# Score operands stacked by transfers of 48, 32 and 16 partitions, and a causal corner zeroed by GpSimd

**Profile.** The page is one execution under the profiler, slowest core; times in us unless marked ns, Lnnn a source line. Parts: engine busy times, 40 slices in busy tenths (PEclk is TensorE's granted clock), DMA queues, the critical chain, the costliest instruction groups (busy, mean ns, idle before and its releaser), DMA issues. The chain is left out here.

```text
span 10630.5 us, 101592 instructions
## 1 busy us (share of the span) xinstructions
PE 8101.7 (76%) x34228; PEld 3995.5 (38%) x34228; DVE 8122.4 (76%) x12583; ACT 4281.5 (40%) x8183; POOL 3406.1 (32%) x1895
## 2 busy tenths in 40 slices
PE   5778787787867877777777778778777787777877
PEld 2343343433434334343343434334343243432434
DVE  5776968779687696877868778687786967869677
ACT  2424434254342533425335253342534435344342
POOL 0340614315043150422505225151240513406134
PEclk8898988889888898888989889898898988989889
DMA  3020020200202002030020300202011020200202
GB/s 72 1 43 6 4 45 0 48 1 8 41 0 48 1 11 38 0 48 1 17 33 0 49 1 20 29 0 49 1 29 21 0 49 1 36 13 4 45 0 48
DMA packets 249261, 230.18 MB, mean 22 GB/s; under 512 B 24006, under 2 KB 208582, under 8 KB 248534
## 3 DMA queue, kind: packets, MB, share of 16 engines
q1 hardware_dynamic: 248732, 223.49, 12.8%
HBM read 151.60 MB, written 70.25 MB: 21 GB/s over the span
## 5 line engine op out<-in xcount | busy, mean ns | idle before, releaser
L557 POOL TENSOR_TENSOR arena<-arena 128x1024 f32<-128x1024 f32 x1024 | 2409.3, 2354 | 2146.3 <-DVE arena L928 879.0
L696 ACT ACTIVATE PS<-arena,Aneg 128x512 f32<-128x512 f32 x2048 | 1413.6, 691 | 2046.5 <-DVE XNT L968 1079.9
L619 ACT ACTIVATE arena<-PS 128x512 f32<-128x512 f32 (+3 forms) x3072 | 1312.7, 501 | 957.6 <-PE PS L1135 800.7
L836 DVE TENSOR_REDUCE pm<-PS 128x1 f32<-128x512 f32 (+3 forms) x2048 | 1138.7, 584 | 577.4 <-PE PS L1111 396.8
L1230 PE MATMUL PS<-arena,sel 96*128 96x512 bf16 x2048 | 656.8, 404 | 1037.4 <-DVE arena L944 549.5
L1108 PE MATMUL PS<-arena 96*128 96x512 bf16 (+3 forms) x3072 | 1114.5, 380 | 370.6 <-PEq L1325 272.1
L511 POOL TENSOR_TENSOR rstd<-ve,mhalf 128x4 f32<-128x4 f32 x96 | 105.1, 1095 | 3168.6 <-DVE ve L734 3168.6
L1242 PE MATMUL PS<-arena,identf 128*128 128x512 f32 x2048 | 1070.6, 649 | 0.0
L1242 PE MATMUL PS<-XNT,identf 128*128 128x512 f32 x2048 | 970.8, 597 | 0.0
L1132 PE MATMUL PS<-arena 99*128 99x512 bf16 (+3 forms) x3072 | 924.3, 330 | 15.5 <-DMA arena<-arena 15.5
L1070 PE MATMUL PS<-identf,arena 128*128 128x128 f32 x1280 | 268.2, 369 | 778.5 <-POOL arena L527 663.4
(11 more groups left out here) (140 smaller groups left out, 13882.6 us busy)
## 6 DMA issues: line engine op xcount, KB each, us to landing
pieces_scratch<-arena SPq DMA_DIRECT2D x272, 192.0 KB, 2.5
arena<-pieces_scratch SPq DMA_DIRECT2D x102, 512.0 KB
arena<-pieces_scratch SPq DMA_DIRECT2D x204, 128.0 KB
arena<-pieces_scratch SPq DMA_DIRECT2D x102, 256.0 KB
arena<-in_x SPq DMA_DIRECT2D x17, 1024.0 KB, 5.6
U<-in_x SPq DMA_DIRECT2D x17, 1024.0 KB, 5.5
out<-X SPq DMA_DIRECT2D x64, 256.0 KB, 18.0
arena<-arena SPq DMA_DIRECT2D x192, 8.0 KB, 1.9
```

Source lines behind the costliest of these rows:

```text
L557: nc.gpsimd.tensor_tensor(DB[:, n % 2], DTU[:, j, half(th)].unsqueeze(1).to_broadcast([P, SP2, TH]), BB[:, SP2 * sg:SP2 * (sg + 1), :], AL ...
L619: A(PT[:, (s % 2) * HG + hh, 0:w], bank(t_bank(n))[:, 0:w], ACT.Exp, scale=DH ** -0.5)\
L696: A(bank(da_bank(m)), DT[:, j, half(th)], ACT.Exp, scale=Aneg[:, j, SP2 * sg + ss:SP2 * sg + ss + 1]).then_inc(S("dA"), 1)
L836: V_.tensor_reduce(out=dst, in_=bank(u % 3)[:, 0:w], op=ALU.max, axis=AX.X, negate=True).then_inc(S("red"), 1)
```

**Starting point.**

- time, median of 3 (lowest to highest): 10632.09 us (10631.8 to 10632.46)
- the profiled execution: 10632.12 us, span 10630.5 us
- TensorE busy, granted clock: 8101.7 us (76%), 0.888
- VectorE, ScalarE, GpSimd busy: 8122.4 (76%), 4281.5 (40%), 3406.1 (32%) us
- DMA: bytes, mean busy share: 230.18 MB, share 0.0 to 0.3 in the 40 slices

**Computes.**

```python
# x: (16, 1024, 256) float32, 16 batches; per batch, one after the other:
x = x + attn(layernorm(x), Wqkv, Wproj)        # 16 heads of 16
x = x + ffn(layernorm(x), weight, bias)        # quantized to a 6-bit grid
x = x + mamba_and_mlp(layernorm(x), ...)
x = x + ffn(layernorm(x), weight, bias)

def attn(x, Wqkv, Wproj):
    q, k, v = split(x @ Wqkv)                   # heads of 16, rotary on q and k
    scores = einsum('bhqd,bhkd->bhqk', Q, K) / sqrt(16)
    scores = where(causal, scores, finfo.min)
    attn = softmax(scores)
    return einsum('bhqk,bhkd->bhqd', attn, V) @ Wproj
```

**Change tried.** Three things are changed. The scratch is laid out as head, piece, row of the head, so that the pieces of one head lie behind each other (for K in reversed order), and each stack is filled by transfers of 48, 32 and 16 partitions instead of six of 16, with the same bytes and the same rows of up to 2 KB. The pieces are stored by 12 transfers of 64 KB for each quarter of the columns instead of 4 of 192 KB. The mask matmul of the transposed scores is gone: GpSimd sets the corner of the weights to zero after Exp, one `affine_select` of 128 x 4 x 128 for each of the 32 steps of a turn that touch the diagonal, the product with V waits for it and is made one step (four units) later, and PT has three buffers instead of two.

```diff
-Q_ORDER = (0, 0, 1, 1, 0, 2)
-K_ORDER = (0, 1, 0, 1, 2, 0)
-SR = DH * len(Q_ORDER)
+RUNS = ((0, 3), (0, 2), (0, 1)), ((0, 3), (1, 3), (2, 3))
+TERMS = sum(hi - lo for lo, hi in RUNS[0])
+SR = DH * TERMS
...
-        PT = view(20480, 4096).rearrange("p (s t) -> p s t", s=2 * HG)
+        PT = [view(at, 2048).rearrange("p (s t) -> p s t", s=HG) for at in (20480, 22528, 29696)]
...
-        pcd = nc.dram_tensor("pieces_scratch", [2, PIECES, C, T], BF16, kind="Internal").ap()
+        pcd = nc.dram_tensor("pieces_scratch", [2, H, PIECES, DH, T], BF16, kind="Internal").ap()
...
-    pv_at = [STEP_AT + HG * (s + 1) for s in range(NST * NG)]
+    pv_at = [STEP_AT + HG * (s + 2) for s in range(NST * NG)]
...
             cols = slice(tc * 2 * P, (tc + 1) * 2 * P)
             sp.wait_ge(S("p3"), 2 * (tc + 1))
-            for qk in range(2):
-                for c in range(NC):
-                    sp.dma_start(pcd[qk, :, c * P:(c + 1) * P, cols].rearrange("n p t -> p n t"),
-                                 PC[:, qk * NC + c, :, cols]).then_inc(S("pcd"), 16)
+            for c in range(NC):
+                heads = slice(c * H // NC, (c + 1) * H // NC)
+                for n in range(PIECES):
+                    sp.dma_start(pcd[0, heads, n, :, cols], PC[:, c, n, cols]).then_inc(S("pcd"), 16)
+                    sp.dma_start(pcd[1, heads, PIECES - 1 - n, :, cols],
+                                 PC[:, NC + c, n, cols]).then_inc(S("pcd"), 16)
...
         def stack(sp, qk, heads, cols):
-            dst, order = ((QS, Q_ORDER), (KS, K_ORDER))[qk]
-            for n in range(len(order)):
-                sp.dma_start(dst[n * DH:(n + 1) * DH, heads, cols],
-                             pcd[qk, order[n], :, cols].rearrange("(h d) t -> d h t", d=DH)[:, heads, :])\
+            row = 0
+            for lo, hi in RUNS[qk]:
+                n = DH * (hi - lo)
+                sp.dma_start(((QS, KS)[qk])[row:row + n, heads, cols],
+                             pcd[qk, heads, lo:hi, :, cols].rearrange("h n d t -> (n d) h t"))\
                   .then_inc(S("stack"), 16)
+                row += n
...
+            for s in range(NST * NG):                      # GpSimd, ahead of its other work
+                if DIAG_STEP[s]:
+                    corner = PT[s % len(PT)][:, :, 0:P]
+                    pool.wait_ge(S("expd"), HG * (s + 1))
+                    nc.gpsimd.affine_select(out=corner, in_=corner, pattern=[[0, HG], [1, P]],
+                                            compare_op=ALU.is_ge, fill=0.0, base=0, channel_multiplier=-1)\
+                      .then_inc(S("cut"), 1)
...
-                    if s >= 2:
-                        act.wait_ge(S("PV"), s - 1)
-                    A(PT[:, (s % 2) * HG + hh, 0:w], bank(t_bank(n))[:, 0:w], ACT.Exp, scale=DH ** -0.5)\
+                    if s >= len(PT):
+                        act.wait_ge(S("PV"), s - len(PT) + 1)
+                    A(PT[s % len(PT)][:, hh, 0:w], bank(t_bank(n))[:, 0:w], ACT.Exp, scale=DH ** -0.5)\
...
-                    diag = q0 == j * P
-                    ins = MM(bank(t_bank(n))[:, 0:w], KS[0:SR + PIECES, h, tile(j)],
-                             QS[0:SR + PIECES, h, q0:q0 + w], start=True, stop=not diag)
-                    if diag:
-                        ins = MM(bank(t_bank(n))[:, 0:P], identb[:, :], mask2[:, :], start=False, stop=True)
-                    ins.then_inc(S("ST"), 1)
+                    MM(bank(t_bank(n))[:, 0:w], KS[0:SR + PIECES, h, tile(j)],
+                       QS[0:SR + PIECES, h, q0:q0 + w], start=True, stop=True).then_inc(S("ST"), 1)
...
                     pe.wait_ge(S("expd"), HG * (s + 1))
+                    if DIAG_STEP[s]:
+                        pe.wait_ge(S("cut"), sum(DIAG_STEP[:s + 1]))
```

More of the change, by code:

```diff
@@ L96, in build @@
         mask1 = sb("mask1", [P, P], BF16)
-        mask2 = sb("mask2", [P, P], BF16)
         cosT = sb("cosT", [P, NT, DH])
@@ L284, in _ @@
                 nc.vector.tensor_copy(mask1[:, :], mst[:, 0, :])
-                nc.vector.tensor_copy(mask2[:, :], mst[:, 1, :])
                 nc.vector.tensor_copy(sel[:, :, :], stage[0:3 * 2 * DS])
@@ L349, in t_unit @@
             return s, hh, g, qc, j, q0, (qc + 1) * TH - q0
+        DIAG_STEP = [q0 == j * P for _, _, _, _, j, q0, _ in (t_unit(HG * s) for s in range(NST * NG))]
         T6 = -(-(NU - NS1 - LAG) // 6) * 6
@@ L422, in store_pieces @@
             sp.wait_ge(S("p3"), 2 * (tc + 1))
-            for qk in range(2):
-                for c in range(NC):
-                    sp.dma_start(pcd[qk, :, c * P:(c + 1) * P, cols].rearrange("n p t -> p n t"),
-                                 PC[:, qk * NC + c, :, cols]).then_inc(S("pcd"), 16)
-        def stack(sp, qk, heads, cols):
-            dst, order = ((QS, Q_ORDER), (KS, K_ORDER))[qk]
-            for n in range(len(order)):
-                sp.dma_start(dst[n * DH:(n + 1) * DH, heads, cols],
-                             pcd[qk, order[n], :, cols].rearrange("(h d) t -> d h t", d=DH)[:, heads, :])\
+            for c in range(NC):
[4 more added lines that the diff above has]
+                                 PC[:, NC + c, n, cols]).then_inc(S("pcd"), 16)
+        N_PCD = 16 * NC * 2 * PIECES
+        def stack(sp, qk, heads, cols):
+            row = 0
[3 more added lines that the diff above has]
+                             pcd[qk, heads, lo:hi, :, cols].rearrange("h n d t -> (n d) h t"))\
                   .then_inc(S("stack"), 16)
+                row += n
         def ones_rows(sp, heads):
@@ L440, in ones_rows @@
               .then_inc(S("stack"), 16)
-        N_STACK = 2 + 4 * len(Q_ORDER)
+        N_STACK = 2 + 4 * len(RUNS[0])
         LOW, HIGH = slice(0, H // 2), slice(H // 2, H)
@@ L447, in front_transfers @@
             store_pieces(sp, 1)
-            sp.wait_ge(S("pcd"), 16 * 2 * NC * 2)
+            sp.wait_ge(S("pcd"), N_PCD * 2)
             if in_loop:
@@ L454, in front_transfers @@
             store_pieces(sp, 3)
-            sp.wait_ge(S("pcd"), 16 * 2 * NC * NT // 2)
+            sp.wait_ge(S("pcd"), N_PCD * NT // 2)
             stack(sp, 1, LOW, half(1))
@@ L1014, in vector_program @@
             tile_stats(2, NT - 1)
-            dve.wait_ge(S("pcd"), 16 * 2 * NC * NT // 2)
+            dve.wait_ge(S("pcd"), N_PCD * NT // 2)
             quant_half(1, 2, 1)
@@ L1145, in tensor_program @@
                         ins = MM(PS[VW * hh:VW * (hh + 1), 6, TH - w:TH], V[:, j, g * HG + hh, :],
-                                 PT[:, (s % 2) * HG + hh, 0:w], start=j == 0, stop=s == last_of[oc])
+                                 PT[s % len(PT)][:, hh, 0:w], start=j == 0, stop=s == last_of[oc])
                     ins.then_inc(S("PV"), 1)
```

**Outcome.** Run time went down by 1.7%.

| | before | after |
|---|---|---|
| time, median (lowest to highest) | 10631.94 us (10629.89 to 10632.46) | 10451.42 us (10440.87 to 10454.63) |
| the profiled execution's span | 10630.5 us | 10452.9 us |
| ratio, 95% interval | | 0.9829 (0.9812 to 0.9846) |
| TensorE, GpSimd busy | 8101.7, 3406.1 us | 7977.8, 3733.5 us |

The account below looks back on a forecast made before the run. The prediction took the end of each turn to be bound by the queue of stack transfers. Savings of 144 us at turn ends, 12 us ahead of the loop and 56 us in attention made 212 us less: 10420 us, range 10330 to 10520.

Parts of the forecast that it names:

- The kernel is bound by the stack transfers at the end of each turn: End of each turn: 5.5 MB of stack transfers take 48 us; no engine works for 17.9 us before the next turn.
- The rate, forecast as one of 170 GB/s for all of them: Stack transfers: 48, 32 and 16 partitions move about 170 GB/s instead of 114, so 5.5 MB take 32 us, not 48.
- The end of the turn: Stacks end near 789, before the last output rows; next turn starts near 797 to 798, saving 9 us in each turn.
- A start of the stacks some 4 us later: SyncE's queue: eight more store issues of 0.47 us each, and stores spread less evenly, start the stacks some 4 us later.
- 12 us ahead of the loop: Before the loop of turns: the faster stack transfers save some 12 us once.
- The attention loop, 3.5 us a turn: Attention loop: 128 fewer mask matmuls leave 4 to 5 us, less the last corner's wait; net 3.5 us a turn, 56 us.
- the 1 to 1.5 us that were to come back behind the last corner: Attention loop's last step: GpSimd's corner of about 1.15 us is hidden except there, costing 1 to 1.5 us.
- The danger, a corner of 4 us or more: Attention loop: 32 such corners pace its 116 us, some 25 us a turn against 12 saved, 10830 us; slower given 0.05.

**Why the prediction was right, and which of its terms were off.**

The main cause: the stack transfers end each turn, since all engines wait at the barrier for them, and their destination's width and place set their rate. With 48, 32 and 16 partitions instead of 16 each they run faster, and with that one thing undone the kernel took 10645.5 us against 10451.4 us, 194 us. The forecast of 10420 us, within 10330 to 10520, named this cause, and the time came out at 10451 us. Four of its terms were off: the rate, the later start and the time ahead of the loop promised too much, the attention loop too little, and a slip in the sum also pulled it down. These partly cancel, so that the total came nearer than its terms; that part is luck.

- **The kernel is bound by the stack transfers at the end of each turn.** Right. TensorE waited there for 18.1 us a turn before and 12.5 us after, no engine at work for 17.7 and 12.1 us of it, and with the transfers back at 16 partitions for 23.4 us, at 112 to 113 GB/s.
- **The rate, forecast as one of 170 GB/s for all of them.** This term was mis-sized. 16 partitions ran at about 110 GB/s, 32 at 196 to 199, and the 48, which carry half of the bytes, at only 121 to 138. By Q's share of 3.1 MB, at middles of 129, 197 and 110, that is 12.2 + 5.3 + 4.8 = 22.3 us, or 141 GB/s, where 170 would be 18.5 us. For all 5.5 MB it is 39 us instead of 32, so the transfers still ended behind the output rows and the gap stayed at 12.5 us; about 9 us had been forecast. With the same transfers put into other partitions, the 48 rows into 48 to 95, they ran at 216 to 221 GB/s, the gap was 5.6 us, and the kernel took 10360 us.
- By the Trainium skill, "SBUF — State Buffer", section on the DMA port swizzle, partitions 0 to 3 and 32 to 35 lie on one port, and so on, so 48 rows from 0 load four ports twice, and 48 rows from 48 reach twelve. The runs agree on which placement is slow. The 170 GB/s that the forecast worked out from it as an estimate is too high for the slow 48 rows: 129 was measured, and the measurement decides.
- **The end of the turn: last output rows issued at 790.0 us, about 5 us for them to land and clear the barrier, next turn at 797 to 798 us.** The 5 us were right: where the stacks no longer end last, the next turn began 4.6 us after the last output rows' issue. But 790 and 5 are 795, so the forecast's own terms give 12 us a turn and not the 9 it went on with; by this slip the total came out nearer to the measured one.
- **A start of the stacks some 4 us later.** Right in kind, a little too small: 4.9 us a turn, as 12 stores at 0.61 us from one to the next replace four. The forecast had taken 0.47 us for a store, which is what the issue of a stack transfer takes. Cutting the old stores into 12 by itself moved the start by 2.6 us and the gap by 2.4 us, 34 us in all. By the same rule 4.9 us are about 4.5 us, some 70 us a launch that the change gives away; this is worked out, not run. At 16 partitions a transfer and about the same rate, the gap was 5.3 us longer behind the new stores (23.4 us) than behind the old (18.1), which agrees.
- **12 us ahead of the loop.** Wrong: 1 us was won, the first score matmul coming at 151.8 instead of 152.9 us. The width is worth 12.1 us there, but GpSimd's pieces come faster there than SyncE can issue 48 stores, and all but the first part of K was asked for 8.5 us later (111.2 instead of 102.7 us). The late start had been counted for the loop alone.
- **The attention loop, 3.5 us a turn.** Right in kind, too small: 148.1 us fell to 143.1, the mean of 16 turns. The 128 mask matmuls at 0.06 us are 7.7 us of TensorE, most of which came through, as it ran back to back; the 1 to 1.5 us that were to come back behind the last corner were 0.3. With the attention part alone the kernel took 10573 us against 10628; its loop gained 4.9 us, but the gap grew by 1.4 us a turn, in turns with one slow store issue. The third weight buffer and the later product by themselves changed nothing in the launch (ratio 0.9997).
- **The danger, a corner of 4 us or more.** Did not come: 0.64 us each, 32 a turn, with 0.3 us of waiting for it by TensorE in a whole turn. Its price had been put too high as well: 32 corners of 4 us are 128 us, 12 more than the 116 us stretch they were to pace, and not 25.

So the barrier gave 5.6 us a turn instead of 9 and the loop 5.0 instead of 3.5; with 0.5 us elsewhere in the turn that is 11.2 us from one turn to the next, where 12.5 had been forecast. Of the 177.5 us by which the profiled execution is shorter, 176 are these 16 turns, and 1 us lies ahead of the loop.

**What to carry to other kernels.**

Here a DMA share of 1.1 stood beside 110 GB/s and beside 220, and the difference lay at the destination. So where the share is full and the rate is low, look at which partitions a narrow transfer fills, and try the same transfer on others before changing its size. Count what a new layout costs on the other side, too: more and less regular stores delay everything behind them on the issuing queue, and where transfers set the end nearly all of that delay is lost. Removing a matmul of 0.06 us paid here, where TensorE ran back to back; where it waits for others, look first at what ends its wait.

**What the runs showed of the hardware that was not expected.**

- The rate of a scratch-to-stack transfer by destination: over the 16 turns, 16 partitions 111 to 112 GB/s on the mean wherever they lie, 32 partitions (48 to 79, or 16 to 47) 199 to 200, 48 partitions 129 at 0 to 47 and 219 at 48 to 95. The slow 48 are slower than 32 partitions in either place.
- The issue of a store takes 0.57 us on SyncE when its 128 rows are cut by head into 8 times 16 in the destination, 0.43 us when they stay one dimension, and 0.49 to 0.51 us for three pieces of 128 rows in one.
- In the kernel with the attention part alone, 15 of 16 turns had one store issue of 1.4 to 2.2 us, and nearly every one stood beside a transfer of kind instruction; the stack transfers began 1.2 us late on the mean. The cause was not tested.
- `affine_select` on 128 x 4 x 128 float32 took 0.637 us, about half of the 1.15 us of a two-input GpSimd instruction with as many columns.
